# A fused block of two attentions, MLPs and routed experts: norm statistics in halves, one q eviction on VectorE, scores ahead of the second head's turning

## The diff under test

In attention, for both stages: the second head's turning of a chunk (head 1) moves on TensorE from between places C and D to the start of the next chunk, behind the next scores, and its eviction on VectorE goes between the maxima of heads 0 and 1 of the next chunk. The first q of each group (place B of chunk 0) is evicted by VectorE, no longer by ScalarE. The LayerNorm statistics, one pass over 4 batches in every second chunk, become a pass over 2 batches in every chunk, ahead of the maxima, and their aggregation stands ahead of head 0's eviction. In a1 the first norm runs one group further ahead (LEAD), and GpSimd's norm steps are put on other chunks.

```diff
--- before.py
+++ after.py
@@ -224,12 +224,14 @@
     pieces = [(-1, "C", "z", 0, "act")]
     if not self_attn:
         pieces += [(-1, "D", "y", 0, "act")]
-    pieces += [(0, "B", "q", 0, "act"), (0, "E", "k", 0, "act"), (0, "C", "q", 1, "act"),
+    pieces += [(0, "B", "q", 0, "dve"), (0, "E", "k", 0, "act"), (0, "C", "q", 1, "act"),
                (1, "B", "v", 0, "dve"), (1, "E", "k", 1, "act"), (1, "C", "q", 2, "act"), (1, "D", "v", 1, "dve"),
                (2, "B", "v", 2, "dve"), (2, "E", "k", 2, "act"), (2, "C", "q", 3, "act"),
                (3, "B", "v", 3, "dve"), (3, "E", "k", 3, "act")]
     piece_at = {(chunk, place): i for i, (chunk, place, *_) in enumerate(pieces)}
     NP = len(pieces)
+
+    LEAD = 3 if self_attn else 2
     Z = 0
     Y = 0 if self_attn else 1
     taken_per_group = {e: sum(p[4] == e for p in pieces) for e in ("act", "dve")}
@@ -386,8 +388,9 @@
 
                 g, c = divmod(n, HC)
 
-                pe.wait_ge(taken_act, [taken(g, i)[1] for i, piece_ in enumerate(pieces)
-                                       if piece_[2] in ("q", "k") and piece_[3] == c][-1])
+                for i, piece_ in enumerate(pieces):
+                    if piece_[2] in ("q", "k") and piece_[3] == c:
+                        pe.wait_ge(taken_sem[piece_[4]], taken(g, i)[1])
                 if n == 0 and WIDE > keys:
                     pe.wait_ge(k_cleared, 2)
 
@@ -469,6 +472,7 @@
 
             def chunk(n):
                 if n > 0:
+                    turn(n - 1, 1)
                     turn(n - 1, 2)
                     turn(n - 1, 3)
                 if n > HC + 1:
@@ -479,7 +483,6 @@
                 place(n, "E")
                 turn(n, 0)
                 place(n, "C")
-                turn(n, 1)
                 place(n, "D")
                 if n + 1 < CHUNKS:
                     scores(n + 1)
@@ -495,6 +498,7 @@
                 place(-1, where)
             for n in range(CHUNKS):
                 chunk(n)
+            turn(CHUNKS - 1, 1)
             turn(CHUNKS - 1, 2)
             turn(CHUNKS - 1, 3)
             project_out(CHUNKS - HC - 2)
@@ -550,7 +554,6 @@
             def chunk(n):
                 exps(n, 0)
                 exps(n, 1)
-                place(n, "B")
                 exps(n, 2)
                 exps(n, 3)
                 place(n, "E")
@@ -564,7 +567,7 @@
                 exps(0, j)
                 for i in range(FIRST + j * share, min(FIRST + (j + 1) * share, NP)):
                     take(0, i, 0)
-            for n, where in ((-1, "C"), (-1, "D"), (0, "B"), (0, "E"), (0, "C"), (0, "D")):
+            for n, where in ((-1, "C"), (-1, "D"), (0, "E"), (0, "C"), (0, "D")):
                 place(n, where)
             for n in range(1, CHUNKS):
                 chunk(n)
@@ -572,11 +575,12 @@
         @block.vector
         def _(dve):
 
-            def first_stats(g, p):
-
+            def first_stats(g, half):
+
+                p = g % 2
                 if self_attn:
                     dve.wait_ge(in_loaded[p], landed(g, p))
-                for b in range(BG):
+                for b in range(2 * half, 2 * half + 2):
                     src = xin[p][:, b, :] if self_attn else w.xr[:, batch_cols(g, b)]
                     last = nc.vector.bn_stats(st[:, b, :], src)
                 last.then_inc(stats, 1)
@@ -585,7 +589,7 @@
 
                 if g:
                     dve.wait_ge(xhat_done if self_attn else z_done, g)
-                dve.wait_ge(stats, g + 1)
+                dve.wait_ge(stats, 2 * g + 2)
                 for b in range(BG):
                     last = nc.vector.bn_aggr(mv[:, b, :], st[:, b, :])
                 last.then_inc(aggr, 1)
@@ -599,13 +603,13 @@
                 else:
                     nc.vector.tensor_scalar(veps[:, :], mv[:, :, 1], EPS, None, ALU.add).then_inc(var, 1)
 
-            def second_stats(g, p):
-
+            def second_stats(g, half):
+                p = g % 2
                 if self_attn:
                     dve.wait_ge(x1_done, g + 1)
                 else:
                     dve.wait_ge(in_loaded[p], landed(g, p))
-                for b in range(BG):
+                for b in range(2 * half, 2 * half + 2):
                     src = x1[:, b, :] if self_attn else yin[p][:, b, :]
                     last = nc.vector.bn_stats(st2[0:keys, b, :], src)
                 last.then_inc(stats2, 1)
@@ -613,7 +617,7 @@
             def second_aggr(g):
                 if g:
                     dve.wait_ge(z_done if self_attn else y_done, g)
-                dve.wait_ge(stats2, g + 1)
+                dve.wait_ge(stats2, 2 * g + 2)
                 for b in range(BG):
                     last = nc.vector.bn_aggr(mv2[0:keys, b, :], st2[0:keys, b, :])
                 last.then_inc(aggr2, 1)
@@ -628,8 +632,12 @@
                     return
                 bank = bank_of(g, i)
                 dve.wait_ge(proj, g * NP + i + 1)
-                nc.vector.tensor_tensor(v[p][:, b, :], bank[0:keys, :], aw.bv[0:keys, :],
-                                        ALU.add).then_inc(taken_dve, 1)
+                if what == "q":
+                    nc.vector.tensor_scalar(q[p][:, b, :], bank[:, :], aw.bq[:, b:b + 1], None,
+                                            ALU.add).then_inc(taken_dve, 1)
+                else:
+                    nc.vector.tensor_tensor(v[p][:, b, :], bank[0:keys, :], aw.bv[0:keys, :],
+                                            ALU.add).then_inc(taken_dve, 1)
 
             def place(n, where):
                 found = piece_in(n, where)
@@ -679,7 +687,14 @@
                 g, c = divmod(n, HC)
                 if n > 0:
                     reciprocal(n - 1, 3)
+
+                if c < 2 and g + 2 < G:
+                    second_stats(g + 2, c)
+                if c > 1 and g + LEAD + 1 < G:
+                    first_stats(g + LEAD + 1, c - 2)
+                if n > 0:
                     maxima(n, 0)
+                    take_turned(n - 1, 1)
                     maxima(n, 1)
                     take_turned(n - 1, 2)
                     maxima(n, 2)
@@ -694,43 +709,47 @@
                     maxima(n, 3)
                 reciprocal(n, 1)
                 place(n, "B")
+                if c == 1 and g + 2 < G:
+                    second_aggr(g + 2)
+                if c == 3 and g + LEAD + 1 < G:
+                    first_aggr(g + LEAD + 1)
                 take_turned(n, 0)
                 reciprocal(n, 2)
                 if c == 1 and g + 2 < G:
-                    second_stats(g + 2, g % 2)
-                if c == 3 and g + 3 < G:
-                    first_stats(g + 3, (g + 3) % 2)
-                take_turned(n, 1)
-                if c == 1 and g + 2 < G:
-                    second_aggr(g + 2)
                     second_var(g + 2)
-                if c == 3 and g + 3 < G:
-                    first_aggr(g + 3)
-                    first_var(g + 3)
+                if c == 3 and g + LEAD + 1 < G:
+                    first_var(g + LEAD + 1)
                 place(n, "D")
 
             def first_norm(g):
-                first_stats(g, g % 2)
+                first_stats(g, 0)
+                first_stats(g, 1)
                 first_aggr(g)
                 first_var(g)
 
             def second_norm(g):
-                second_stats(g, g % 2)
+                second_stats(g, 0)
+                second_stats(g, 1)
                 second_aggr(g)
                 second_var(g)
 
             first_norm(0)
             second_norm(0)
+            for i in range(FIRST):
+                take_v(0, i, 0)
             for j in range(HPC):
                 maxima(0, j)
-            for i in range(NP):
+            for i in range(FIRST, NP):
                 take_v(0, i, 0)
             first_norm(1)
             second_norm(1)
             first_norm(2)
+            if LEAD > 2:
+                first_norm(3)
             for n in range(CHUNKS):
                 chunk(n)
             reciprocal(CHUNKS - 1, 3)
+            take_turned(CHUNKS - 1, 1)
             take_turned(CHUNKS - 1, 2)
             residual(CHUNKS - HC - 2)
             take_turned(CHUNKS - 1, 3)
@@ -815,15 +834,14 @@
                 g, c = divmod(n, HC)
                 if n > 0:
                     scale(n - 1, 3)
-                if g + 2 < G:
-                    if c == 0:
-                        first(g + 2, g % 2)
-                    elif c == 1 and self_attn:
-                        affine(g + 2)
-                    elif c == 2:
-                        second(g + 2, g % 2)
-                    elif c == 3:
-                        residuals(g + 2)
+                if c == 0 and g + LEAD < G:
+                    first(g + LEAD, (g + LEAD) % 2)
+                if c == 1 and g + 2 < G:
+                    residuals(g + 2)
+                if c == 2 and g + 2 < G:
+                    second(g + 2, g % 2)
+                if c == 3 and g + 3 < G and self_attn:
```

(4 more changed lines are left out.)

## The computation

```python
def _mha(x, y, ...):
    xn = _ln(x, lnx_g, lnx_b)
    yn = _ln(y, lny_g, lny_b)
    q = jnp.einsum('bsc,hcd->bhsd', xn, wq)
    k = jnp.einsum('btc,hcd->bhtd', yn, wk)
    v = jnp.einsum('btc,hcd->bhtd', yn, wv)
    a = jax.nn.softmax(jnp.einsum('bhsd,bhtd->bhst', q, k) * D ** (-0.5), axis=-1)
    if causal:
        ...
        a = a * mask
    o = jnp.einsum('bhst,bhtd->bhsd', a, v)
    o = o.transpose(0, 2, 1, 3).reshape(x.shape[0], x.shape[1], H * D)
    x_out = x + o @ li1_w + li1_b
    ...
x = _ln(xx, ln1_g, ln1_b)
x = x + _mha(x, x, ..., causal=True)
x = _ln(x, ln2_g, ln2_b)
return x + _mha(x, ee, ..., causal=False)
```

## Where the time went without the edit

| | |
|---|---|
| time, median of 3 runs | 1982.56 us (1982.43 to 1983.21) |
| the profiled execution, its own time | 1982.9 us |
| its span in the trace | 1981.2 us |
| TensorE matmul, busy of the span | 1655.2 us (84%) |
| VectorE | 1363.4 us (69%) |
| ScalarE | 1213.3 us (61%) |
| GpSimd | 1149.7 us (58%) |
| scores and values of attention a1 | from 54.3 us to about 612 us |
| scores of attention a2 | from 844.9 us to 1350.3 us |

### Profiler output for the unedited kernel

One profiled execution on the slowest core, in us unless ns is written; L12 is line 12 of the kernel. 1 busy time (PEld: TensorE's weight loads), 2 busy tenths in 40 slices (PEclk: granted clock), 3 DMA queues, 4 the chain that ended last, 5 costly groups with the idle time before them and its releaser, 6 DMA issues. The chain is left out here.

```text
span 1981.2 us, 49932 instructions
## 1 busy us (share of the span) xinstructions
PE 1655.2 (84%) x16568; PEld 1237.1 (62%) x16568; DVE 1363.4 (69%) x4066; ACT 1213.3 (61%) x5431; POOL 1149.7 (58%) x1195
## 2 busy tenths in 40 slices
PE   3689999989997898599999999997998059999970
PEld 2356666666665566266666666665776059999970
DVE  1488888888887577277778777876775525676651
ACT  0488777877787343277777777774554036666650
POOL 3587777777765366456565656543222377775526
PEclk9799999999999899599999999998999579999995
DMA  3000000004300000000000000003010023434332
GB/s 85 12 7 12 7 13 7 7 13 129 92 2 2 1 1 1 7 5 4 5 4 5 3 6 4 2 2 108 28 31 19 20 85 118 120 113 124 102 85 81
DMA packets 111275, 72.88 MB, mean 37 GB/s; under 512 B 18208, under 2 KB 104224, under 8 KB 111072
## 3 DMA queue, kind: packets, MB, share of 16 engines
q1 hardware_dynamic: 97552, 46.92, 8.3%
q0 software_dynamic: 9824, 21.78, 3.8%
q10 hardware_dynamic: 3696, 1.58, 0.3%
HBM read 36.68 MB, written 33.55 MB: 35 GB/s over the span
## 5 line engine op out<-in xcount | busy, mean ns | idle before, releaser
L540 ACT ACTIVATE a_e<-a_ps_s,a_nmax 128x128 f32<-128x128 f32 (+1 forms) x2048 | 675.8, 369 | 193.6 <-DVE a_nmax L642 190.5
L812 POOL TENSOR_TENSOR a_e<-a_e,a_rden 128x512 f32<-128x512 f32 (+1 forms) x512 | 444.5, 871 | 369.6 <-DVE a_rden L659 368.2
L540 ACT ACTIVATION_READ_ACCUMULATOR a_e<-a_ps_s,a_nmax 128x1 f32 x2048 | 470.3, 230 | 0.0
L413 PE MATMUL a_ps_t<-ident,a_e 128*128 128x128 f32 (+1 forms) x2048 | 322.5, 283 | 64.9 <-POOL a_e L812 62.0
L413 PEld LDWEIGHTS a_ps_t<-ident,a_e 128*128 128x128 f32 (+1 forms) x2048 | 232.7, 145 | 214.5 <-POOL a_e L812 135.2
L642 DVE TENSOR_REDUCE a_nmax<-a_ps_s 128x4 f32<-128x512 f32 (+1 forms) x512 | 283.3, 575 | 67.0 <-PE a_ps_s L399 66.9
L1561 ACT ACTIVATE moe_h<-moe_ps_h,moe_w 128x128 f32<-128x128 f32 x640 | 183.1, 369 | 100.0 <-PE moe_ps_h L1515 98.2
L655 DVE COPY a_eT<-a_ps_t 77x512 f32<-77x512 f32 x256 | 174.3, 681 | 65.8 <-PE a_ps_t L413 65.2
L651 DVE TENSOR_TENSOR a_eT<-a_ps_t,later 128x512 f32<-128x512 f32 x256 | 175.1, 684 | 61.8 <-PE a_ps_t L413 61.5
L1438 POOL DMA_INDIRECT moe_back<-y_slots,slot x128 | 125.2, 978 | 104.3 <-DVE xr L1621 65.0
L1515 PE MATMUL moe_ps_h<-moe_xT,moe_w 128*128 128x128 f32 x1280 | 171.2, 277 | 6.0 <-ACT moe_xT L1551 6.0
(11 more groups left out here) (214 smaller groups left out, 2847.0 us busy)
## 6 DMA issues: line engine op xcount, KB each, us to landing
x_slots<-zeros SPq DMA_DIRECT2D x4, 2560.0 KB, 20.7
moe_x<-x_slots SPq DMA_DIRECT2D x160, 64.0 KB
y_slots<-moe_y SPq DMA_DIRECT2D x160, 64.0 KB
a_xin<-in_x SPq DMA_DIRECT2D x16, 256.0 KB, 2.8
a2m_xin<-in_x SPq DMA_DIRECT2D x16, 256.0 KB, 2.9
out<-xr POOLq DMA_DIRECT2D x8, 512.0 KB, 4.8
w<-in_W SPq DMA_DIRECT2D x1, 2048.0 KB, 8.4
w<-in_W SPq DMA_DIRECT2D x8, 256.0 KB, 4.5
```

The source lines that it names most:

```text
L413: last = nc.tensor.transpose(ps_t[j % 2][0:keys, bcols(b)], e[:, j, b, :], w.ident[:, :])
L540: last = nc.scalar.activation(e[:, j, b, :], ps_s[j][:, b * WIDE:b * WIDE + keys], ACT.Exp, bias=nmax[:, j, b:b + 1], accum_out=den[:, n % ...
L812: nc.gpsimd.tensor_tensor(e[:, j, :, :], e[:, j, :, :], by, ALU.mult).then_inc(e_scaled, 1)
```

## On the chip

Change in run time: +0.87%.

| | before | changed |
|---|---|---|
| median | 1982.52 us (1982.43 to 1983.21, 4 runs) | 1999.93 us (1998.31 to 2001.49, 4 runs) |
| ratio | | 1.0087, 95% interval 1.0070 to 1.0104 |
| span of the profiled execution | 1981.2 us | 1999.5 us |

What follows compares the result with a forecast made beforehand. The prediction took TensorE to bound both attention stages. Its idle time, 45 us in the first and 24 us in the second, made 69 us; two fifths, 28 us, would return, giving 1954 us, between 1936 and 1976.

Steps and rivals of the forecast that it cites:

- TensorE's idle time is what can be won: Both attentions: TensorE, busy 91.4 and 95.0 of 100 us, bounds them; its idle time is what the change can return.
- two fifths of it come back: Both attentions: 28 us of TensorE's 69 us of idle return, the rest going to the new waits.
- 69 us worked out over both attentions: TensorE's waits at turnings and scores: 45 us over 557 us of the first attention, 24 us over 505 us of the second.
- With the scores ahead of the second head's turning, that turning fills TensorE's waiting time: On TensorE, the turning fills the wait for heads 2 and 3; scores no longer stand behind a turning held by GpSimd.
- The late fourth maximum, 0.6 us, of which ScalarE can absorb 0.2: VectorE's eviction between the first two maxima (0.68 us) delays the fourth some 0.6 us; ScalarE had about 0.2 us to spare.
- the losing side: Delayed fourth maximum holds ScalarE, VectorE's chain becomes the limit: 0.3 us net more per chunk, 2020 us; slower given 0.13.
- The fourth turning waits 0.3 us for the second's eviction: On TensorE, the fourth turning has to wait some 0.3 us for VectorE's eviction of the second turned head.
- The first q on VectorE ends ScalarE's wait in chunk 0: Once a group ScalarE waits for q[0]'s projection, 6.5 us in five times; with VectorE evicting it, most of TensorE's scores' wait goes.
- The halved statistics run while VectorE waits: On VectorE, the statistics run while it would wait for the scores, not ahead of a turned head's eviction.
- the sum: 16.3 us idle in 200 over 557 us are 45 us; 9.7 in 200 over 505 us are 24 us; 28 us expected back.

## Looking back

### Why the prediction was wrong

The prediction had 1954 us, 28 us faster. The change measured 1999.93 us for 1982.52 us, ratio 1.0087 (1.0070 to 1.0104). The main cause is the new place of the second head's eviction: VectorE made it before the next scores, in time that it had to spare, and now makes it behind them, between the first two maxima. The fourth turning, which needs the bank that this eviction empties, waits for it; the product with v, its eviction and the fourth maximum follow later, and ScalarE, whose fourth exponentials the next scores need, idles. With both moves of the second head undone, the turning and the eviction, and the rest of the change kept, the kernel took 1945.93 us (0.9809); these moves alone, put into the old kernel, took it to 2036.06 us (1.0265). With only the turning undone and the eviction left at its new place it took 2020.99 us, more than the whole change. The order costs 54 us in the changed kernel, three quarters of it in a2; the rest of the change, without it, gains 38.

Point by point:

- **TensorE's idle time is what can be won; two fifths of it come back, and the new waits take only the rest.** This step failed. It took the waits that the trace listed (69 us worked out over both attentions) as a fund and did not follow what would end last in a chunk once they were gone. In a1 the matmuls' waits did go: at the turnings for GpSimd from 11.0 us in 200 us to nothing, at the scores from 5.3 to 1.4 us. In their place came 10.5 us of the fourth turning waiting for the second's bank, and a second wait of ScalarE for a maximum in every chunk. In a1 a group of four chunks still fell from 35.56 to 34.28 us; in a2 it rose from 33.22 to 33.89 us, and TensorE was busy for 94.2 us of 100 where it had been for 95.0.
- **With the scores ahead of the second head's turning, that turning fills TensorE's waiting time.** It does, but this gains nothing: the two moves of the second head cost in every kernel they were put into, 52 us in the old one, 28 in the one with the q eviction, 54 in the one with q eviction and norm part.
- **The late fourth maximum, 0.6 us, of which ScalarE can absorb 0.2.** The mechanism was named, and the losing side was even put at 0.3 us a chunk and 2020 us, but it was held unlikely. For a1 the two sizes were right: there the fourth maximum ends 6.52 us after the start of the scores with the new order and 5.97 us without it, 0.55 us later, and ScalarE idles for 0.34 us. For a2 both were wrong, as they were read from a1 alone: the maximum ends at 6.28 and 5.43 us, 0.85 us later, and ScalarE, which had nothing to spare, idles for 0.86 us. Without the order the fourth turning already waits 0.30 us for GpSimd in a1, and in a2 its matmuls wait for nothing, so the new wait adds more in a2. The order costs a group 0.6 us in a1 (34.28 for 33.69) and 2.3 us in a2 (33.89 for 31.60).
- **The fourth turning waits 0.3 us for the second's eviction.** It was 0.43 us, in every chunk, and it was not carried on: the output projection, the product with v, its eviction and the fourth maximum all stand behind it on TensorE and VectorE. With the turning back ahead of the scores that wait is 0.65 us in a2 and the product starts 0.62 us late; the turning behind the scores adds 0.23 us.
- **The first q on VectorE ends ScalarE's wait in chunk 0.** Right. Alone it took the kernel to 1967.50 us (0.9933; two of its eight runs took 1980), chunk 0 from 10.36 to 9.27 us in a1 and from 9.44 to 8.65 in a2. Not all of the freed time comes back: TensorE's wait for GpSimd at the turnings rose from 11.0 to 13.8 us in 200 us of a1.
- **The halved statistics run while VectorE waits.** This gains only without the new order. With the q eviction and without the order, adding the whole norm part took the kernel from 1967.50 to 1945.93 us; with the q eviction and the order it went from 1995.95 to 1999.93 us (a group of a1 34.64 and 34.28, one of a2 33.90 and 33.89, and a start 8.4 us longer). So the order not only costs, it also takes the norm part's gain. Halves, lead and GpSimd's order were not tried apart, so which of them gains is open.
- **The start was left out of the sum.** One more group of norms ahead of the loop puts GpSimd's first scaling at 90.93 us where it was at 82.29, and the second chunk's scores of a1 come 7.8 us later. It is paid once; without the new order the norm part is worth more than that, with it not.
- **The clock was left out.** At the end of a2 the granted clock is 0.66 in slices of 10 us of the changed kernel and 1.00 in the old one; the last two chunks take 10.3 us for the 7.8 just ahead of them, 5 us in all.
- **The lengths in the sum.** That of a1, 557 us, took its scores to end at about 612 us; the last ones start at 630.8. From the second chunk's scores on they span 543.8 us, which makes 44 us of the 45 and changes nothing.

The sum of the stages: +7.8 at the start, -13.4 in a1, -0.3 between, +20.0 in a2, +4.2 behind it, 18.3 us, the difference of the two spans. The Trainium skill's page Perfetto Trace Analysis, section Optimization Strategy, advises to find the gaps of the engine that one optimises for and to make what they wait for start sooner or end faster. In a1 the trace agrees: the listed gaps shrank, and TensorE's busy share rose from 91.4 to 94.1 of 100 us. In this kernel the order of the engine that gives the answer (VectorE) also had to be followed to the next thing due on it, the fourth maximum.

### What to carry to other kernels

An eviction has a cheap place and a dear one on the same engine. With the second head's eviction moved behind the scores, VectorE stood idle for 0.69 to 1.03 us ahead of the first maximum in three of four chunks of a2, and in the same kernel with the eviction ahead of them for 0.22 us at most; and the 0.68 us of work behind the scores delayed the product with v, its eviction and the fourth maximum. Before moving work across such a point, write down what must be finished after it (here the fourth maximum for ScalarE and the product's eviction for the k projection) and add the moved time to each; a sum of idle time is a ceiling and no forecast. If one part serves two stages of different sizes, do this for both: here 0.34 us a chunk reached ScalarE in a1 and 0.86 us in a2. And a part of a change can be worth something only while another part is absent: the norm part gained 22 us without the new order and nothing with it.

### What the runs showed of the hardware

At the end of a2 the granted clock of TensorE fell for several slices of 10 us (0.66 to 0.69) only in kernels with a late fourth maximum. In the changed kernel TensorE waited 0.83 us at a turning and 1.17 us at the scores that follow, and those scores already run slow (32 matmuls in 2.00 us, for 1.13 at the full clock):

```profile
1341.08 0.66 PE L416 MATMUL a_ps_t<-ident,a_e 128*77 128x128 f32 x4 [0.83 <-POOL a_e L831]
...
1342.91 2.00 PE L402 MATMUL a_ps_s<-a_k,a_q 32*128 32x77 f32 x32 [1.17 <-ACT a_e L544]
```

In the same chunk the product with v (32 matmuls) takes its usual 1.08 us again, so the clock falls and comes back within a chunk. From then on a chunk takes 10.3 us. The same fall, with chunks of 10.1 to 10.3 us, was there with the order alone, with q eviction and order, and with only the turning put back, and not in the old kernel, with the q eviction alone or without the order, where such chunks take 6.93 us and the longest of these waits is 0.83 us. A single slice at a lower clock occurs without a late fourth maximum too: with the fourth maximum put ahead of the product's eviction one slice was at 0.83 and the last chunk of a2 took 8.16 us for 7.0, and in the old kernel the slice of a1's last scores was at 0.83. The Trainium skill, page TensorE: Matmul & The Clock Gate, section A second HAM failure mode: psum-queue depth-cycling, tells of a kernel whose short idle times between groups of matmuls make the clock go back and forth. By the pattern the trace agrees: the clock is 0.66 over a slice, between its two levels of 1.2 and 2.4 GHz, chunk after chunk. What tips it was not tried.
